# Key one-hots built for ten tiles per VectorE instruction, in seven slots of five tiles

### Which function is being tuned?

```python
def _L0_gnn_ref(weight, ps_w, review_feat, cj, ci, src, dst):
    feat = weight * cj
    pa = jax.nn.sigmoid(review_feat @ ps_w.T)          # one weight for each edge
    msg = pa * feat[src]
    h = jax.ops.segment_sum(msg, dst, num_segments=weight.shape[0])
    return h * ci

edge_index = jnp.stack([src, dst])                     # edges sorted by dst
x = _layernorm(x + _L0_gnn_ref(x, L0_gnn_ps_w, edge_attr_64, node_vec1, node_vec1_n2, src, dst))
x = _layernorm(x + _L1_gnn_ref(x, edge_index, ...))    # two mean aggregations
x = _layernorm(x + _L2_gnn_ref(x, edge_index, ...))    # aggregation along src and along dst
x = _layernorm(x + _L3_gnn_ref(x, ...))                # one sum aggregation
```

### Which lines change?

One instruction makes KOH (LOH, and each weighted copy) for an even group and the one after it, ten tiles; group 24 is made alone. The pair is announced to TensorE at once, by an increment of two. The slots are seven: groups 0 to 23 take slot g modulo 6 and group 24 the seventh. A pair g, g + 1 with g from 6 to 22 waits until TensorE has done group g - 5; the first three pairs wait in the same way for groups 19, 21 and 23 of the turn before, and group 24 for group 24 of the turn before. An unused tile of SBUF is given up for the slots. Everything between the groups stays where it was.

```diff
--- before.py
+++ after.py
@@ -244,10 +244,9 @@
         slots = pairs[:, :, :].bitcast(FP8)
         with ExitStack() as lay0:
             W = sb("W", [P, NB, BN], F32, lay0)
-            KOH = sb("KOH", [P, OG * OG, K2], F16, lay0)
-            LOH = sb("LOH", [P, OG * OG, P], F16, lay0)
-            KWH = sb("KWH", [P, 2, OG * OG, K2], F16, lay0)
-            room = sb("room", [P, 1024], F32, lay0)
+            KOH = sb("KOH", [P, 7 * OG, K2], F16, lay0)
+            LOH = sb("LOH", [P, 7 * OG, P], F16, lay0)
+            KWH = sb("KWH", [P, 2, 7 * OG, K2], F16, lay0)
             ea = sb("ea", [P, 2, BT, D], F32, lay0)
             G = sb("G", [P, BT, D], F32, lay0)
         ring = sb("ring", [P, 2 * CH, UC], BF16)
@@ -356,6 +355,10 @@
 
             return g + 1 + (1 if g >= SPLIT else 0)
 
+        def slot_of(g):
+
+            return 6 * OG if g == GR - 1 else g % 6 * OG
+
         def tiles_of(r):
 
             return min(LG, BT - r * LG)
@@ -632,19 +635,19 @@
                 step(e.tensor_scalar(row[:, 0:D], at(XS, j), XSC, None, ALU.mult))
                 x3r(e.scalar_tensor_tensor(row[:, D:2 * D], at(XS, j), XSC, row[:, 0:D], ALU.mult, ALU.subtract))
 
-            def one_hot(to, g, col, width):
-
-
-                full = [P, OG, width // 2, 2]
-                s0 = g % OG * OG
+            def one_hot(to, g, n, col, width):
+
+
+                full = [P, n, width // 2, 2]
+                s0 = slot_of(g)
                 twos = iota_key[:, 0:width].rearrange("p (c s) -> p c s", s=2).unsqueeze(1).to_broadcast(full)
-                want = kl[:, col * BN + OG * g:col * BN + OG * (g + 1), :].unsqueeze(2).to_broadcast(full)
-                return e.tensor_tensor(to[:, s0:s0 + OG, :].rearrange("p t (c s) -> p t c s", s=2), twos, want, ALU.is_equal)
-
-            def weighted(g):
-
-                t0, t1 = max(FT, OG * g), OG * (g + 1)
-                s0 = t0 % (OG * OG)
+                want = kl[:, col * BN + OG * g:col * BN + OG * g + n, :].unsqueeze(2).to_broadcast(full)
+                return e.tensor_tensor(to[:, s0:s0 + n, :].rearrange("p t (c s) -> p t c s", s=2), twos, want, ALU.is_equal)
+
+            def weighted(g, n):
+
+                t0, t1 = max(FT, OG * g), OG * g + n
+                s0 = slot_of(g) + t0 - OG * g
                 full = [P, t1 - t0, K2 // 2, 2]
                 hot = KOH[:, s0:s0 + t1 - t0, :].rearrange("p t (c s) -> p t c s", s=2)
                 for c in range(2):
@@ -675,13 +678,15 @@
                 flat = KPF[:, 0:2 * BN].unsqueeze(2).to_broadcast([P, 2 * BN, 2])
                 step(e.tensor_copy(kl[:, :, :], flat))
                 for g in range(GR):
-                    need(e, win_ready, GR * i + g - OG + 1)
-                    v = step(one_hot(KOH, g, 0, K2), False)
-                    ins = one_hot(LOH, g, 1, P)
-                    if g >= SPLIT:
-                        e.wait_ge(dve_step, v)
-                        ins = weighted(g)
-                    ohr(ins)
+                    if g % 2 == 0:
+                        m = min(2, GR - g)
+                        need(e, win_ready, GR * i + (g - 4 if 6 <= g < GR - 1 else min(g - 5, 0)))
+                        v = step(one_hot(KOH, g, m * OG, 0, K2), False)
+                        ins = one_hot(LOH, g, m * OG, 1, P)
+                        if g + m > SPLIT:
+                            e.wait_ge(dve_step, v)
+                            ins = weighted(g, m * OG)
+                        ohr(ins, m)
                     if g == 1:
                         e.wait_ge(dst_in, 16 * (i + 1))
                         step(e.tensor_scalar(dlc[:, :], dstc[:, :], base[:, bass.ds(2 * i, 1)], None, ALU.subtract))
@@ -710,7 +715,7 @@
             make_keys(0)
             build_turn(0, first=True)
             loop(TURNS - 2, lambda i: build_turn(i + 1), (st, mvr, x3r, evr, odr, dotr, ohr, owr, kpr),
-                 (1 + GR + 1 + 2 * 2 + 2 * 1 + 2 * 3 + 1 + 11, 2, 2, 1, 1, 2, GR, LR, 1))
+                 (1 + (GR + 1) // 2 + 1 + 2 * 2 + 2 * 1 + 2 * 3 + 1 + 11, 2, 2, 1, 1, 2, GR, LR, 1))
             build_turn(TURNS - 1, last=True)
             for b in range(2):
                 rows_stats(TURNS - 1, b)
@@ -1561,7 +1566,7 @@
                 elif g >= SPLIT:
                     need(e, w_out, DG * i)
                 for q in range(OG):
-                    t = (g * OG + q) % (OG * OG)
+                    t = slot_of(g) + q
                     at = slice(q * K2, (q + 1) * K2)
                     ins = e.matmul(PS[:, g % 2, at], LOH[:, t, :], KOH[:, t, :], start=True, stop=True)
                     if g * OG + q >= FT:
```

### What did one profiled run look like?

The page is one execution under the profiler, slowest core; times in us unless marked ns, Lnnn a source line. Parts: engine busy times, 40 slices in busy tenths (PEclk is TensorE's granted clock), DMA queues, the critical chain, the costliest instruction groups (busy, mean ns, idle before and its releaser), DMA issues.

```text
span 2289.0 us, 56168 instructions
## 1 busy us (share of the span) xinstructions
PE 1910.0 (83%) x17365; PEld 1420.7 (62%) x17365; DVE 1742.8 (76%) x4662; ACT 1199.0 (52%) x2702; POOL 1090.0 (48%) x946
## 2 busy tenths in 40 slices
PE   1038888888888888888888888889999999999998
PEld 1027777777777777777777777755555555555555
DVE  5779999999999999999999999835567654444322
ACT  0026776776776676677667767746656500011111
POOL 3637777777777777777777777500000000000001
PEclk9999988888888898888988989989999999999999
DMA  4424344444444444444444444357676698888984
GB/s 118 111 59 123 118 120 119 130 128 121 127 130 129 120 120 119 122 134 121 136 128 122 119 120 119 93 217 285 259 274 255 238 322 287 283 271 244 297 284 144
DMA packets 235425, 387.18 MB, mean 169 GB/s; under 512 B 63091, under 2 KB 172170, under 8 KB 228585
## 3 DMA queue, kind: packets, MB, share of 16 engines
q1 hardware_dynamic: 202918, 352.42, 45.5%
q0 software_dynamic: 32448, 34.04, 8.0%
HBM read 299.84 MB, written 86.43 MB: 169 GB/s over the span
## 4 chain that ended last, share of the span: by engine, by line
PE 40%; DVE 26%; issue 13%; POOL 12%; DMA 4%; ACT 4%; DVEq 1%; SPq 0%; ACTq 0%; POOLq 0%
PE PS L1709 26%; POOL G L964 11%; DVE KWH L652 5%; DVE OHW L668 5%; DVE KOH L642 4%; PE PS L1589 3%; DVE LOH L642 3%; DVE ea L605 3%; PE PS L1692 2%; PE PS L1613 2%; PE PS L1566 2%; PE PS L1579 2%; DMA PW<-pa_dram,pidx 2%; ACT spare L1468 1%; PE PS L1569 1%
## 5 line engine op out<-in xcount | busy, mean ns | idle before, releaser
L964 POOL DMA_INDIRECT G<-y_dram,srcc x850 | 985.5, 1159 | 318.7 <-issue 257.2
L1709 PE MATMUL PS<-ring,XB 125*128 125x500 fp8e4 (+1 forms) x3250 | 694.8, 369 | 3.6 <-DMA ring<-at_dram 3.6
L1347 ACT ACTIVATE pairs<-PS 128x500 fp8e4<-128x500 f32 (+1 forms) x650 | 394.7, 616 | 368.9 <-PE PS L1569 225.0
L1709 PEld LDWEIGHTS PS<-ring,XB 125*128 125x128 f16 x3250 | 318.9, 99 | 318.0 <-issue 7.4
L1566 PE MATMUL PS<-KOH,LOH 128*128 128x100 f16 x3125 | 394.0, 227 | 145.1 <-DVE KWH L652 88.3
L1566 PEld LDWEIGHTS PS<-KOH,LOH 128*128 128x128 f16 x3125 | 258.2, 108 | 232.6 <-issue 142.0
L1052 POOL DMA_DIRECT2D out<-OUTS x12 | 15.9, 1323 | 794.9 <-DVE OUTS L881 740.0
L1589 PE MATMUL PS<-W,Y 125*64 125x125 f32 x2500 | 344.3, 290 | 0.0
L1376 ACT ACTIVATE pairs<-PS 125x1024 fp8e4<-125x1024 f32 (+1 forms) x350 | 325.2, 929 | 24.1 <-PE PS L1579 22.6
L1589 PEld LDWEIGHTS PS<-W,Y 125*64 125x64 f32 x2500 | 289.5, 147 | 23.8 <-issue 2.7
L642 DVE TENSOR_TENSOR LOH<-iota_key,kl 128x640 f16<-128x640 f16 x625 | 301.3, 482 | 0.0
(11 more groups left out here) (217 smaller groups left out, 1723.5 us busy)
## 6 DMA issues: line engine op xcount, KB each, us to landing
ring<-at_dram SPq DMA_DIRECT2D x240, 640.0 KB, 5.4
ea<-edge_attr SPq DMA_DIRECT2D x52, 1088.0 KB
at_dram<-pairs SPq DMA_DIRECT2D x50, 800.0 KB
a_dram<-pairs SPq DMA_DIRECT2D x50, 768.0 KB
ring<-a_dram SPq DMA_DIRECT2D x60, 640.0 KB, 4.8
G<-y_dram,srcc POOLq DMA_INDIRECT x850
ring<-at_dram SPq DMA_DIRECT2D x20, 320.0 KB, 3.4
a_dram<-pairs SPq DMA_DIRECT2D x50, 32.0 KB
```

Source lines behind the costliest of these rows:

```text
L964: e.indirect_dma_start(out=to, out_offset=None, in_=table, in_offset=bass.IndirectOffsetOnAxis(ap=index, axis=axis)).then_inc(s, 16)
L1347: e.activation(to, frm, ACT.Copy, scale=CSC, saturate=False).then_inc(cnt_out, 1)
L1709: ins = e.matmul(sums, XB[:, PLANE[p], h, 0:P], moving, start=h == 0, stop=h == NB - 1)
```

### How long did it take before?

| | before |
|---|---|
| median of 3 runs | 2290.47 us (2289.0 to 2292.77) |
| profiled execution: time, span | 2290.58 us, 2289.0 us |
| busy share of the span: TensorE, VectorE, ScalarE, GpSimd | 83%, 76%, 52%, 48% |
| granted TensorE clock, mean | 0.931 |
| chain that ended last: TensorE, VectorE, issue, GpSimd | 40%, 26%, 13%, 12% |

### What was expected?

VectorE was taken as first limit, losing 3.4 us a turn (84 us), until GpSimd becomes the limit with 1.75 us a turn (44 us) to give; taking 1.5 us a turn, 37 us, gave 2253 us, between 2238 and 2280.

### Did it help?

Change in run time: +0.46%.

| | before | after |
|---|---|---|
| median | 2289.29 us (2287.38 to 2292.77, 5 runs) | 2300.35 us (2299.8 to 2300.98, 5 runs) |
| ratio, 95% interval | | 1.0046 (1.0032 to 1.0061) |
| span of the profiled execution | 2289.0 us | 2298.2 us |
| VectorE busy, instructions | 1742.8 us, 4662 | 1677.0 us, 3762 |
| GpSimd busy, instructions | 1090.0 us, 946 | 1129.1 us, 946 |

The kernel became slower by 0.46%, 11 us. VectorE did lose the 900 instructions and 66 us of busy time; GpSimd, whose instructions nobody touched, gained 39 us. The granted TensorE clock does not explain a longer time: it is 0.935 in the mean, against 0.931 before. The page of the kernel after, with its first line and the shares of the chain that ended last, says who sets the end now: VectorE stood at 26% of that chain and GpSimd at 12%, and now they stand at 8% and 27%.

What follows compares the result with a forecast made beforehand.

Steps and rivals of the forecast that it cites:

- GpSimd's own work stays as it is: In the 25 build turns, the forecast added nothing to GpSimd's gather time when it counted the gain.
- its wait for TensorE: GpSimd's gathers idle for TensorE 32.3 us per 1000: 1.75 us a turn, 44 us in the stage, all it can give back.
- VectorE is the first limit: In a build turn VectorE is busy 52.08 of 54.26 us, TensorE 45.33; VectorE hardly ever waits.
- an instruction less saves its fixed cost: VectorE, each turn: 24 one-hots at 0.08 us and 12 weighted copies at 0.12 go, 3.4 us; 84 us over 25 turns.
- the weighted copy: VectorE's KWH instruction: 500 elements take 0.37 us, 0.12 us of it fixed; 12 fewer a turn.
- the seven slots and the late announcement of a pair cost nothing: Slots keep run-ahead about as it was; pairs reach TensorE a little later, which wait-free VectorE should absorb.
- The way to the other side: GpSimd's chain stretches: 0.08 us on each of 34 gathers, 2.7 us a turn, about 2315 us; chance of slower 0.08.

### Why was the prediction wrong?

The forecast was a gain of 37 us, to 2253 us; the kernel took 2300.35 us, 11 more than before. The step that failed is that GpSimd's own work stays as it is, so that its wait for TensorE is slack which VectorE can take up.

The main cause: VectorE's saved time became waiting for GpSimd, and VectorE's unbroken run of one-hots and weighted copies for groups 14 and 15 came to lie on the moment at which GpSimd issues the two key gathers KS and PW. In 15 of the 21 turns that were counted one of the two was held to the end of that run (the hold), so KS and PW went from 1.325 and 1.022 us in the mean to 2.149 and 1.907, and VectorE then waited for what they bring: 60.3 us in 1000 us of the stage, against 5.4 before. With two openings of 0.04 us in that run, and nothing else changed, the kernel took 2284.58 us instead of 2300.35 (before the change: 2289.29), and the two gathers 1.474 and 1.192 us.

Point by point:

- That VectorE is the first limit, and that an instruction less saves its fixed cost, 3.4 us a turn by the sum: right in kind, the size somewhat too large. After the change a turn takes 54.95 us and holds 3.24 us of waiting for PW; without it 51.7 us are left, where the kernel before takes 54.66 with 0.28 us of such waiting. That is 2.7 us a turn. With the openings, the turns in which VectorE waited for nothing from PW also took 51.7 us. The fixed cost of KOH is 0.07 us: the next step follows after 0.33 us for 500 elements and 0.59 us for 1000. The Trainium skill, on its page "Perfetto Trace Analysis", section "Optimizing Scalar/DVE Operations", puts an overhead of about 60 ns on a VectorE operation in SBUF; the trace agrees with its 0.07 us. The term that was too large is the weighted copy, put at 0.12 us fixed: the next step follows two of 500 elements after 0.66 us and two of 1000 after 1.18 us, which is 0.07 us each too, and 36 instructions at 0.07 us make 2.5 us.
- That the seven slots and the late announcement of a pair cost nothing: right. With the pairs announced together in seven slots, but five tiles in each instruction, the kernel took 2279.2 us, less than before the change.
- That GpSimd's own work stays as it is, and that its wait for TensorE, 44 us in the stage, is slack which VectorE can take up; 37 us of it were forecast as gain. This step failed, twice over. The sum put the growth of GpSimd's work at nothing, but the key gathers grew by 1.7 us a turn, 43 us in 25 turns, as much as the whole slack. The wait did shrink, from 32.3 to 10.5 us in 1000, about 1.2 us a turn and near the 1.5 that were forecast, but the longer gathers used up all of it and more. And the wait is not free slack but part of a loop: groups 12 to 14 free the buffers of G, GpSimd fills them with 34 gathers and then fetches the keys, and VectorE needs the keys to go on. With the openings, when GpSimd had less to do, that wait was back at 24.2 us in 1000. Making the keys two groups earlier freed the key gathers wholly (1.197 and 0.969 us), and the kernel took 2358.21 us, because GpSimd then waited 82.8 us in 1000 for buffers.
- Of the hold and the loop, the hold is the larger for the sign, but neither alone explains what was missing from the forecast. With the openings alone VectorE still waited 42.0 us in 1000 for PW. Freeing the first buffers two groups earlier took 2292.59 us, openings alone 2284.58, both together 2252.35, with VectorE's wait for PW down to 23.6 us in 1000. That this is near the forecast's 2253 us does not bear the forecast out: it took two edits that the change does not have.
- The way to the other side that the forecast named, that fewer gaps in VectorE's work stretch GpSimd's chain, was the right kind, but it was put on the wrong instructions. It was priced as 0.08 us on each of the 34 gathers of G; these stayed at 1.15 us, and all of it fell on the two key gathers, which stand in front of VectorE's wait.

With groups 14 and 15 made singly the kernel took 2306.28 us and PW was still held for up to 3.66 us: two short unbroken runs in a row acted as a long one. So what decided here is not the number of elements in an instruction, but where the unbroken run lies against the issue. That is not the whole rule: in the kernel before, PW was issued twice 0.04 us after the start of the same eight short instructions and took 1.21 us. What makes the difference stays open.

What stays open: why the kernel with five tiles in each instruction and paired announcement is 10 us faster than the one before the change, of which 4.5 us are VectorE's shorter wait for PW; and why the executions of the kernel with groups 18 and 19 made singly fall into two kinds, five of 2286.53 to 2290.46 us and five of 2297.2 to 2300.04. How much of VectorE's wait is the landing of PW's data, and not its issue, no edit has tested.

### What carries over to other kernels?

When two engines are nearly as full and each waits for the other by turns, a wait in the profile is not yet slack: follow who waits for whom over more than one turn before counting it as gain. Work out where the faster engine's instructions will lie against the other engine's issues, above all those on which it waits next itself. If VectorE is ahead of a gather that GpSimd issues, an opening in its run just before the wait can give back more than it costs, as it did here.

### What did the runs show of the hardware?

A gather issued by GpSimd at the start of VectorE's unbroken run of 16-bit one-hot and multiply instructions for groups 14 and 15 was mostly held through all of them: PW, 0.97 us by itself, took 3.38 us behind a run of KOH, LOH and two KWH, and 3.65 us behind eight instructions of half the length (KOH, LOH and two KWH, twice). Of the gathers of the kernel after the change, those issued within 0.15 us of the start of a run of such instructions were longer than the shortest of their kind by 0.92 us in the mean (147 of them), those issued later in a run by 0.28 us (276), those outside by 0.02 us (442).

The mean of the 147 hides two kinds. In 66 cases the run follows straight on the writing of OHW, and all 66 gathers ended after the run, 1.25 to 2.52 us longer than the shortest; the 81 at the start of other runs were at most 0.51 us longer. Even behind OHW it is no fixed rule: in the kernel before, 47 gathers at the start of a run of four instructions were 1.30 to 1.50 us longer, but PW, at the start of the eight instructions for groups 14 and 15, only 0.24 us in its two cases. What decides it is not explained here.

An opening of 0.04 us, made by letting the next instruction wait until the one before has finished, was enough: 1.78 us instead of 3.70 for KS at the same place.

The end of a gather's issue is not yet its data. In the last 23 turns of the kernel after the change the data of PW landed 1.51 to 1.73 us after its issue ended in the seven turns in which the DMA engines moved less than 60 GB/s in that time, and 2.10 to 3.71 us after it in the sixteen with 85 to 309 GB/s. That this traffic is what delays them was not tested.

The Trainium skill's page "SBUF — State Buffer", section "SBUF: two separate sides", says that VectorE and GpSimd share a port pair as an exclusive lock: a VectorE instruction with two SBUF inputs that starts first has it for the whole instruction, and a GpSimd instruction that reads SBUF is shut out. KOH, LOH and KWH have two inputs each in SBUF, and the indices of the gathers lie there too. The trace agrees in kind: KS ended 1.06 us after the run, about its 1.19 us by itself, as if it had begun at the run's end. It differs in reach: by the 3.38, 3.65 and 3.70 us the hold lasted over several instructions in a row, not over one. Which access of a gather is held, no run here shows.
